# Fused dot products and a transposed block maximum on VectorE, with softmax weights normalised after the sums

## The edit

VectorE computes all sixteen dot products: parts 2 and 3 stand in its program after the first step of B's layer norm. GpSimd and ScalarE lose their share of them. The block maximum is formed on VectorE by two 32x32 transposes in place of two TensorE operations, and four clock-holding matmuls then stand together in TensorE's program. ScalarE's squares come first in its period, and its exponential of the logits comes after the copy of the transposed attention input. The weights are spread unnormalised; the block sums are formed just before the weighted sums, and their reciprocal is applied when the sums are read out of PSUM.

```diff
 # GpSimd
-    products(A, 2)
-    products(A, 3)
 def spread_weights(tile):
-    done(pool, "weighted", tile)
+    done(pool, "exped", tile)
-    weight[:] ... block_mask ... ALU.mult
+    expo[:] ... block_mask ... ALU.mult

 # ScalarE
     if A:
-        sum_products(A, 2)
-        sum_products(A, 3)
-        exp_logits(A)
+        squares(A)
     if B:
         attention_in(B)
         evacuate_a(B)
     if A:
-        squares(A)
+        exp_logits(A)
...
 def mean_and_square(tile):
     done(act, "summed", tile)
-    act.activation(mean_var[:, 0, :], bank[0][:, 0:D], ACT.Copy)
-    act.activation(mean_sq[:], bank[0][:, 0:D], ACT.Square)
+    done(act, "rdenned", tile)
+    act.activation(mean_var[:, 0, :], bank[0][:, 0:D], ACT.Copy, scale=inv_sum[:, 0:1])
+    act.activation(mean_sq[:], bank[0][:, 0:D], ACT.Square, scale=inv_sum[:, 0:1])

 # TensorE
 def block_sums(tile):
     done(pe, "esummed", tile)
-    pe.matmul(bank[1][:, P:P + ST], same_block, expo_sum[:], start=True, stop=True)
+    done(pe, "rdenned", tile, 1)
+    for s in range(ST):
+        last = pe.matmul(bank[1][s * BL:(s + 1) * BL, 0:1], block_mask, expo_sum[:, s:s + 1], ...)
...
     if B:
         project_stats(B)
-        hold_clock(2)
     if A:
-        logit_max_rows(A)
-        hold_clock(2)
-        block_max_cols(A)
+        hold_clock(4)
     if C:
         project_out(C)
     if B:
         transpose_a(B)
-    if A:
-        block_sums(A)
     if B:
         query(B)
         key(B)
         value(B)
     if C:
         transpose_z(C)
     if A:
+        block_sums(A)
         weighted_sums(A)

 # VectorE
 def dots(tile, part):
-    dve.tensor_tensor_reduce(out=product[:, c % JR, :], ...)
+    dve.tensor_tensor_reduce(out=product[part % 2][:, c % JR, :], ...)
+def logit_max(tile):
+    dve.tensor_reduce(row_max[:, 0:ST], logit ..., AX.X, ALU.max)
+    dve.transpose(row_max_t[:], row_max[:])
+def block_max_rows(tile):
+    dve.tensor_reduce(block_max[:], row_max_t ..., AX.X, ALU.max)
+    dve.transpose(block_max_t[:], block_max ... broadcast_to([P, SQ // Q, Q]))
+def invert_sum(tile):
+    dve.reciprocal(inv_sum[:], bank[1][:, 0:1])
...
     if A:
         dots(A, 0)
         dots(A, 1)
     if B:
         token(B)
     if A:
-        logit_max_of_rows(A)
+        dots(A, 2)
     if B:
         norm_mean(0, B)
         token_scale(B)
     if A:
-        logit_max_of_blocks(A)
+        dots(A, 3)
     if B:
         token_out(B)
     if A:
-        shift_logits(A)
+        logit_max(A)
     if B:
         norm_mean(1, B)
+    if A:
+        block_max_rows(A)
+        shift_logits(A)
     if C:
         attention_out(C)
     if A:
         sum_expo(A)
     if C:
         norm_mean(2, C)
         attention_scale(C)
         residual(C)
-    if A:
-        normalise(A)
+    if B:
+        query_bias(B)
     if C:
         norm_mean(3, C)
     if B:
-        query_bias(B)
         key_bias(B)
+    if A:
+        invert_sum(A)
     if A:
         maxima2(A)
```

More of the change, by code:

```diff
@@ L37 @@
 BL = P // Q
+SQ = 32
 HEADS, HD = 8, 64
@@ L45 @@
 LN_TOK, LN_ATT, LN_H, VAR_EPS = 1e-5, 1e-6, 1e-5, 1e-8
-C_ID, C_ONES, C_BLK, C_MASK, C_HALF = 0, 128, 256, 384, 416
+C_ID, C_ONES, C_MASK, C_HALF = 0, 128, 256, 288
 C_EPS = C_HALF + 1
@@ L69, in constants @@
     c[:, C_ONES:C_ONES + P] = 1.0
-    c[:, C_BLK:C_BLK + P] = p[:, None] // Q == p[None, :] // Q
     c[:, C_MASK:C_MASK + BL] = p[:, None] // Q == np.arange(BL)[None, :]
@@ L97, in audio_tower @@
         ones = const[:, C_ONES:C_ONES + P]
-        same_block = const[:, C_BLK:C_BLK + P]
         block_mask = const[:, C_MASK:C_MASK + BL]
@@ L127, in audio_tower @@
         xx = [sb(f"xx{i}", P, 2, ST * JR * D) for i in range(2)]
-        product = sb("product", P, JR, D)
-        products_of = {part: sb(f"products{part}", P, JR, D) for part in (2, 3)}
+        product = [sb(f"product{i}", P, JR, D) for i in range(2)]
         max2, max1 = sb("max2", P, ST, 2 * D), sb("max1", P, ST, D)
         logit = sb("logit", P, ST * JR)
-        logit_max, block_max, block_max4 = sb("logit_max", P, ST), sb("block_max", ST, BL), sb("block_max4", ST, BL, Q)
-        shifted, expo, weight = sb("shifted", P, ST * JR), sb("expo", P, ST * JR), sb("weight", P, ST * JR)
-        expo_sum, inv_sum = sb("expo_sum", P, ST), sb("inv_sum", P, ST)
+        row_max, row_max_t = sb("row_max", P, SQ), sb("row_max_t", P, SQ)
+        block_max, block_max_t = sb("block_max", P, SQ // Q), sb("block_max_t", P, SQ)
+        shifted, expo = sb("shifted", P, ST * JR), sb("expo", P, ST * JR)
+        expo_sum, inv_sum = sb("expo_sum", P, ST), sb("inv_sum", P, 1)
         spread = sb("spread", P, ST, JR, BL)
@@ L209, in audio_tower @@
         stored = [sem(f"stored{i}") for i in range(2)]
-        names = """prod2 prod2b prod3 prod3b dot0 dot1 dot2 dot3 maxed2 maxed1 squared lmaxed lmaxT bmaxed0 bmaxed bmaxT shifted exped esummed denned rdenned
-            weighted spreaded summed maxT maxq meaned msqed varred reluedv statT statevac
+        names = """dot0 dot1 dot2 dot3 maxed2 maxed1 squared rmaxed rmaxT bmaxed bmaxT shifted exped esummed denned rdenned
+            spreaded summed maxT maxq meaned msqed varred reluedv statT statevac
             sprojed bn0 mv0 ve0 rstd0 posb h0ced h1ed bn1 mv1 nm1 ve1 rstd1 off1 a_ined aTed aTevac qed ked ved
@@ L373, in rstd_of @@
                     pool.tensor_tensor(offset[i][:], neg_mean[i][:], rstd[i][:], ALU.mult).then_inc(S[f"off{i}"], 1)
[L375 to L384, removed]
             def carry_state(tile):
@@ L392, in spread_weights @@
             def spread_weights(tile):
-                done(pool, "weighted", tile)
+                done(pool, "exped", tile)
                 done(pool, "summed", tile, 1)
                 pool.tensor_tensor(spread[:].rearrange("p s j b -> p (s j) b"),
-                                   weight[:].rearrange("p (c a) -> p c a", a=1).broadcast_to([P, ST * JR, BL]),
+                                   expo[:].rearrange("p (c a) -> p c a", a=1).broadcast_to([P, ST * JR, BL]),
                                    block_mask.rearrange("p (a b) -> p a b", a=1).broadcast_to([P, ST * JR, BL]),
@@ L511, in squares @@
                 act.activation(xx[p][:, 1, :], xx[p][:, 0, :], ACT.Square).then_inc(S["squared"], 1)
[L513 to L521, removed]
             def exp_logits(tile):
                 done(act, "shifted", tile)
+                done(act, "esummed", tile, 1)
+                done(act, "spreaded", tile, 1)
                 act.activation(expo[:], shifted[:], ACT.Exp).then_inc(S["exped"], 1)
@@ L528, in mean_and_square @@
                 done(act, "summed", tile)
-                act.activation(mean_var[:, 0, :], bank[0][:, 0:D], ACT.Copy).then_inc(S["meaned"], 1)
-                act.activation(mean_sq[:], bank[0][:, 0:D], ACT.Square).then_inc(S["msqed"], 1)
+                done(act, "rdenned", tile)
+                act.activation(mean_var[:, 0, :], bank[0][:, 0:D], ACT.Copy, scale=inv_sum[:, 0:1]).then_inc(S["meaned"], 1)
+                act.activation(mean_sq[:], bank[0][:, 0:D], ACT.Square, scale=inv_sum[:, 0:1]).then_inc(S["msqed"], 1)
             def evacuate_stats(tile):
@@ L672, in _ @@
         def _(pe):
[L673 to L681, removed]
             def block_sums(tile):
                 done(pe, "esummed", tile)
-                pe.matmul(bank[1][:, P:P + ST], same_block, expo_sum[:], start=True, stop=True).then_inc(S["denned"], 1)
+                done(pe, "rdenned", tile, 1)
+                for s in range(ST):
+                    last = pe.matmul(bank[1][s * BL:(s + 1) * BL, 0:1], block_mask, expo_sum[:, s:s + 1],
+                                     start=True, stop=True, tile_position=(0, s * BL))
+                last.then_inc(S["denned"], 1)
             def weighted_sums(tile):
@@ L921, in dots @@
                     dve.wait_ge(x_in[p], 64 * (n + 1))
-                done(dve, f"dot{1 - part}", tile, 1 - part)
+                done(dve, f"dot{(part + 2) % ST}", tile, 1 if part < 2 else 0)
+                if part == 0:
+                    done(dve, "shifted", tile, 1)
                 for c in range(part * JR, (part + 1) * JR):
-                    last = dve.tensor_tensor_reduce(out=product[:, c % JR, :], in0=xx[p][:, 0, c * D:(c + 1) * D], in1=wproj[:],
+                    last = dve.tensor_tensor_reduce(out=product[part % 2][:, c % JR, :], in0=xx[p][:, 0, c * D:(c + 1) * D], in1=wproj[:],
                                                     scale=1.0, scalar=wproj_b[:, 0:1], op0=ALU.mult, op1=ALU.add,
@@ L945, in maxima_of_blocks @@
                                   AX.X, ALU.max).then_inc(S["maxq"], 1)
-            def logit_max_of_rows(tile):
-                for part in range(1, ST):
+            def logit_max(tile):
+                for part in range(ST):
                     done(dve, f"dot{part}", tile)
[L950 to L956, removed]
@@ L958, in per_block @@
-            def per_block(ap):
```

(27 more changed lines are left out.)

## The computation

```python
w = einsum(blocks, w_proj_w) + w_proj_b        # one dot product per row of 256
w = softmax(w, over the 16 rows of a block)
wmean = sum_k w * blocks
wvar  = sum_k w * (blocks - wmean)^2
wstd  = sqrt(wvar + 1e-8)
bmax  = blocks.max(over the 16 rows)
out   = concat(wmean, wstd, bmax) @ s_proj_w + s_proj_b
h     = layernorm(out) * ln_g + ln_b + pos_emb
h     = h + attention(layernorm(h))            # running state over the tokens of a clip
h     = h + ffn(layernorm(h))                  # shared and routed experts
```

## Where the time went without the edit

| what | before |
|---|---|
| median of three executions | 785.38 us (784.91 to 790.16) |
| span of the profiled execution | 791.6 us |
| PE busy | 663.0 us (84%) |
| DVE busy | 565.4 us (71%) |
| POOL busy | 493.8 us (62%) |
| ACT busy | 414.2 us (52%) |
| DVE dot products (L925, 192 in all) | 129.8 us, 730 ns each |
| POOL products (L381, 48) | 113.6 us, 2366 ns each |
| ACT sums of products (L520, 192 instructions) | 76.6 us, 400 ns each |
| DMA, mean over the span | 83 GB/s |

### Profiler output for the unedited kernel

One profiled execution on the slowest core, in us unless ns is written; L12 is line 12 of the kernel. 1 busy time (PEld: TensorE's weight loads), 2 busy tenths in 40 slices (PEclk: granted clock), 3 DMA queues, 4 the chain that ended last, 5 costly groups with the idle time before them and its releaser, 6 DMA issues. The chain is left out here.

```text
span 791.6 us, 11310 instructions
## 1 busy us (share of the span) xinstructions
PE 663.0 (84%) x3060; PEld 390.1 (49%) x3060; DVE 565.4 (71%) x1364; ACT 414.2 (52%) x1021; POOL 493.8 (62%) x615
## 2 busy tenths in 40 slices
PE   0687897897897898898889889889789889797688
PEld 0245455555455555554545544655554555453344
DVE  4447777878858868858877777877687886778453
ACT  2544645746636656556565565574574664542222
POOL 2737856856856875765785675685585687464122
PEclk9987999999989999989999899999899999899679
DMA  8613333303303311311320320330330330100000
GB/s 331 261 48 113 108 120 119 114 13 115 118 6 114 118 62 58 119 54 65 119 102 17 119 103 16 119 113 10 116 113 10 116 115 4 60 7 0 15 3 0
DMA packets 22959, 65.98 MB, mean 83 GB/s; under 512 B 3472, under 2 KB 9952, under 8 KB 22432
## 3 DMA queue, kind: packets, MB, share of 16 engines
q1 hardware_dynamic: 22944, 65.80, 24.1%
HBM read 62.57 MB, written 3.09 MB: 83 GB/s over the span
## 5 line engine op out<-in xcount | busy, mean ns | idle before, releaser
L925 DVE CUSTOM_DVE_ANT_0 product<-xx,wproj,wproj_b 128x256 f32<-128x256 f32 x192 | 129.8, 730 | 11.4 <-DMA xx<-in_x 10.6
L732 PE MATMUL psum<-mats,aT 128*128 128x512 f32 x288 | 131.9, 607 | 2.8 <-ACT aT L555 0.8
L720 PE MATMUL psum<-mats,stats 128*128 128x256 f32 x288 | 87.8, 468 | 46.7 <-DVE stats L944 43.7
L381 POOL TENSOR_TENSOR products<-xx,wproj 128x1024 f32<-128x1024 f32 x48 | 113.6, 2366 | 11.6 <-DMA xx<-in_x 11.5
L720 PEld LDWEIGHTS psum<-mats,stats 128*128 128x128 f32 x288 | 65.1, 233 | 67.1 <-ACT stats L540 29.0
L696 PE MATMUL psum<-xx,spread 128*32 128x512 f32 x768 | 90.2, 611 | 3.6 <-POOL spread L396 3.6
L367 POOL TENSOR_TENSOR ve<-mv,const 128x1 f32<-128x1 f32 x96 | 18.2, 190 | 119.0 <-DVE mv L990 119.0
L511 ACT ACTIVATE xx<-xx 128x4096 f32<-128x4096 f32 x24 | 86.6, 3609 | 0.1
L732 PEld LDWEIGHTS psum<-mats,aT 128*128 128x128 f32 x288 | 53.3, 192 | 63.3 <-issue 58.0
L411 POOL TENSOR_TENSOR kb<-qb,kb 128x512 f32<-128x512 f32 x24 | 74.9, 3122 | 12.0 <-issue 6.1
L520 ACT ACTIVATE products<-products 128x256 f32<-128x256 f32 x192 | 76.6, 400 | 0.0
(11 more groups left out here) (164 smaller groups left out, 1348.2 us busy)
## 6 DMA issues: line engine op xcount, KB each, us to landing
xx<-in_x SPq DMA_DIRECT2D x92, 512.0 KB, 5.6
mats<-in_mats SPq DMA_DIRECT2D x1, 3596.0 KB, 19.1
pos<-in_L_tok_pos_emb SPq DMA_DIRECT2D x48, 64.0 KB, 2.6
tower_out<-h SPq DMA_DIRECT2D x47, 64.0 KB, 2.0
experts<-in_experts SPq DMA_DIRECT2D x1, 2048.0 KB, 8.0
rows<-in_rows SPq DMA_DIRECT2D x1, 1796.0 KB, 11.3
xx<-in_zeros SPq DMA_DIRECT2D x2, 512.0 KB, 4.1
xx<-in_experts SPq DMA_DIRECT2D x1, 1024.0 KB, 4.7
```

The costliest lines, as they stand in the source:

```text
L381: pool.tensor_tensor(product[:], xx[p][:, 0, part * JR * D:(part + 1) * JR * D].rearrange("p (j d) -> p j d", j=JR), wproj[:].rearrange("p ...
L720: last = pe.matmul(bank[4][:, 0:D], stats[p][:, c, :], sproj[:, c, :], start=(c == 0), stop=False)
L732: last = pe.matmul(to, aT[:, c, :], w[:, c, :], start=(c == 0), stop=(c == 1))
L925: last = dve.tensor_tensor_reduce(out=product[:, c % JR, :], in0=xx[p][:, 0, c * D:(c + 1) * D], in1=wproj[:], scale=1.0, scalar=wproj_b[: ...
```

## Timing with the edit

Slower: a run takes 11.5% more time than it did.

| what | before | after |
|---|---|---|
| median | 785.29 us (784.91 to 790.16, 4 runs) | 878.25 us (876.88 to 879.10, 4 runs) |
| ratio | | 1.1154, 95% interval 1.1099 to 1.1210 |
| span of the profiled execution | 791.6 us | 875.8 us (that execution took 877.58 us) |
| PE / DVE busy | 663.0 / 565.4 us | 657.6 / 629.9 us |
| POOL / ACT busy | 493.8 / 414.2 us | 365.8 / 338.2 us |

The kernel became 93 us slower, though GpSimd was relieved of 128 us and ScalarE of 76 us of busy time. A period is counted from one query bias (`qb`, the first step of VectorE behind TensorE's query) to the next. VectorE's busy share hardly moved (71% to 72%), which shows how little a share says here. The period grew by 3.97 us, and 23 of them make 91 us.

What follows compares the result with a forecast made beforehand. The prediction took one chain per period through all engines, from query bias to query bias in 28.25 us, as the bound. A net 4.1 us over 23 periods, 94 us, turned 785.4 into about 880 us, range 840 to 910 us.

Steps and rivals of the forecast that it cites:

- The dots on the chain: Eight VectorE dots of 0.41 us between layer norm's statistics and token's output cost 3.3 us; output about 2.5 us later.
- The exponential behind the copy: ScalarE's table load of 1.28 us falls behind the attention input's copy, VectorE waits; query bias slips by nearly 5 us.
- The net of 4.1 us over 23 periods: Whole kernel: the query bias's slip, less what later waits and the decayed state give back, adds 94 us.
- GpSimd's relief: VectorE's decayed state, which took 1.42 us while GpSimd multiplied, gives back about 1 us.
- The way to the other side: Dots and exponential hide in chain waits, quieter GpSimd saves about 1 us in 24 periods: 761 us; faster: chance 0.06.

## Looking back

### Why the prediction was right, and what it left out

The main cause of the loss of 93 us, shown by runs: the query bias, the first step of VectorE behind TensorE's query, through which every period passes, comes 5.2 us later in its period. Eight dot products on VectorE stand ahead of the attention input, and behind it two delays run side by side, ScalarE's late exponential and TensorE's query at half clock. With the exponential put ahead of the attention input and TensorE kept busy by eight more clock-holding products, while the dots stayed on VectorE, the kernel took 822.70 us, 55.6 us less than the 878.25 us. With the dots given back to GpSimd and ScalarE as well, and five such products in place of eight, it took 793.53 us, 29.2 us less again and 0.9% over the kernel before. Not all of the 29.2 us is the dots': the query ran at 1.00 in 12 of 22 periods with the eight products, and in all 22 with dots given back and five.

| what was done to the changed kernel | time (us) | ratio to before, same chip | mean period (us) |
|---|---|---|---|
| nothing | 878.25 | 1.1154 | 33.00 |
| eight dots given back | 844.23 | 1.0682 | 31.54 |
| exponential ahead of the attention input | 863.39 | 1.0928 | 32.36 |
| eight more clock-holding products | 874.90 | 1.1065 | 32.92 |
| dots given back, exponential ahead | 824.38 | 1.0432 | 30.57 |
| exponential ahead, eight more products | 822.70 | 1.0445 | 30.66 |
| dots given back, exponential ahead, five more products | 793.53 | 1.0091 | 29.37 |

The kernel before took 785.29, 790.55 and 786.27 us beside the first row, the next four and the last two, with a mean period of 29.03 us; differences between rows of two sets carry some 5 us of doubt.

- **The dots on the chain.** The prediction put the token's output, the end of the layer norm that feeds the attention input, about 2.5 us later, because eight dots of 0.41 us stand ahead of it. From the layer norm's statistics to it, the traces show 1.76 us before and 4.55 us after, 2.79 us more. The layer norm itself began 0.56 us earlier, counted from the end of the projection's maxima (5.55 to 4.99 us), so the attention input was 2.45 us later (9.95 to 12.40 us). Right in mechanism and size.
- **The exponential behind the copy.** The prediction had its table load fall behind the attention input, and the query bias slip by nearly 5 us. The load of 1.28 us started at 472.76, right behind the copy, and the query bias moved from 13.54 to 18.73 us after the maxima, 5.19 us. Right. But taking this delay away alone gave only 14.9 us, because the query, at half clock, then was what the query bias waited for (3.1 us a period on average); the prediction did not have that second delay.
- **The net of 4.1 us over 23 periods.** The mean period went from 29.03 to 33.00 us, 3.97 us, and the time rose by 93 us where 94 were forecast. That 880 and 878.25 us lie so close is in part luck. The prediction took every period before for one of 28.25 us; five of 22 lasted 31.1 to 31.4 us, one of them with the output projection of the attention at a granted clock of 0.50 over 3.40 us, as the line below shows. Against the usual 28.25 us the changed period is 4.2 to 5.1 us longer, so the increment was sized a little too small, and the base period too short; the two errors nearly cancel.

```profile
452.60:456.00 3.40, 3.40 (x9) 2.21 (x8) 0.05 (x1) 0.81 (x2) 1.07 (x4) 0.50 0.00 0
```

That line is a stretch of TensorE before the change: length; busy time of PE, PEld, DVE, ACT, POOL; then the granted clock, DMA share, GB/s.

- **GpSimd's relief.** About 1 us was to come back where GpSimd no longer multiplies beside the decayed state. That instruction fell from 1.41 to 0.43 us. The prediction missed that part of it is lost again: the residual, now beside GpSimd's spreading of the weights, rose from 0.49 to 1.26 us. It kept 1.26 us in all six experiments, with the dots given back too, so the dots don't cause it. The unnormalised weights, which GpSimd can spread earlier, may; no run took them back.
- **What was missed: TensorE's clock.** With the attention input later, TensorE idles 4.94 us ahead of it (0.30 us before), and the query runs at a granted clock of 0.50 (1.2 GHz; 1.00 is 2.4 GHz). With the clock held at 1.00 by eight more products and nothing else, the kernel still took 874.90 us, because VectorE waited for the exponential all the same. With the exponential already ahead, the eight products gave 40.7 us (863.39 to 822.70), though the query still ran at 0.55 to 0.64 in 10 of 22 periods; with the dots given back, too, five products gave 30.9 us (824.38 to 793.53). The dots make only a part of the gap: with them given back it was still 2.8 to 3.0 us long. What makes the rest was not tried; the change also takes products of the maximum out of TensorE's program and puts its clock-holding products together.
- **The way to the other side.** The rival forecast was that dots and exponential hide in waits on the chain and the quieter GpSimd saves 1 us a period, for 761 us. The dots did not hide: the wait at their place, for the reciprocal root, is 0.41 us with the dots given back, and they cost 2.79 us there. The exponential did not either: VectorE stood still for 3.83 us ahead of its sum.

The three remedies alone (dots given back, exponential ahead, clock held) give 34.0, 14.9 and 3.4 us, 52 us in sum; together they give 84.7 us. The mean periods, which don't hang on the chip's other runs, say the same: 1.46, 0.64 and 0.08 us alone, 2.18 us in sum, 3.63 us together. None of the three is therefore "the" cost with a figure of its own. What stays open is the remainder of about 7 us over the kernel before on the same chip. Part of it or all can be the price of the five added products: in 12 of 21 periods TensorE was still at them when the attention input was ready, and those periods lasted 29.55 to 29.78 us in place of 28.59 to 28.79, some 11 us together by an estimate from these lengths. The block maximum by transposes, the unnormalised weights and the order of the query bias were not tried one by one.

### What to carry to other kernels

Where engines pass work around in a ring, a busy time saved is worth nothing until the order of each engine's program has been walked through with the new durations: what now stands ahead of the instruction that the next engine waits for? When undoing a part gives back little, look for a second delay that ends at the same wait, and undo both before the part is cleared. And look at the clock behind a new gap in TensorE: here 4.94 us without work were followed by the query at 0.50, and the query is waited for.

### What the runs showed of the hardware

**VectorE and GpSimd slow each other, and moving work moves the place.** VectorE's instructions with two inputs in SBUF, by line and shape between 200 and 650 us (busy us, mean ns; then idle time before), first before the change, then after:

```profile
L1039 DVE TENSOR_TENSOR decayed<-state,decay 128x256 f32<-128x256 f32 x16 | 22.6, 1414 | 0.5
L1061 DVE SCALAR_TENSOR_TENSOR h<-o_raw,rstd,h1b 128x256 f32<-128x256 f32 x15 | 7.3, 485 | 6.2 <-POOL rstd L369 6.2
```

```profile
L1037 DVE SCALAR_TENSOR_TENSOR h<-o_raw,rstd,h1b 128x256 f32<-128x256 f32 x14 | 17.6, 1260 | 5.8 <-POOL rstd L368 5.8
L1015 DVE TENSOR_TENSOR decayed<-state,decay 128x256 f32<-128x256 f32 x13 | 5.5, 426 | 0.4
```

The decayed state, which took 1.41 us, and the residual, which took 0.49 us, changed places: the decayed state lost its neighbour and the residual gained one. In one period after the change GpSimd spread the weights from 442.86 to 443.91 and the residual, begun at 442.93, ended at 444.19, 0.28 us behind it. Before, the decayed state ended at 412.77, also 0.28 us behind the end of GpSimd's multiplication at 412.49. The Trainium skill, "SBUF — State Buffer", SBUF: two separate sides, calls the pair of ports that these two engines share an exclusive lock for a whole instruction; both ends agree with that. GpSimd is held up in its turn: its 128x512 product `kb` took 3.20 us on average before, where it started 0.22 us behind VectorE's 2.28 us maximum over the rows, and 1.27 us after, where the maximum starts behind it.

**A clock held for nothing.** With eight more products per period the mean granted clock of the kernel rose from 0.897 to 0.971, and the time fell by 0.4%, less than the two intervals can tell apart: the exponential, late all the same, decided when VectorE went on.
